# A two-layer graph convolution: who shifts the fetched keys, when they are fetched, and when the values are turned

### Which function is being tuned?

```python
def gcn_conv(x, W, b, src, dst, n):
    h = x @ W
    loops = jnp.arange(n, dtype=src.dtype)
    s = jnp.concatenate([src, loops])
    d = jnp.concatenate([dst, loops])
    deg = jax.ops.segment_sum(ones, d, num_segments=n)
    dis = jnp.where(deg > 0, jax.lax.rsqrt(jnp.maximum(deg, 1e-12)), 0.0)
    norm = dis[s] * dis[d]
    msgs = h[s] * norm[:, None]
    return jax.ops.segment_sum(msgs, d, num_segments=n) + b
...
src, dst = (edge_index[0], edge_index[1])          # 200,000 edges, 6,250 nodes
user_vec = user_emb[user_idx]
g = jax.nn.relu(gcn_conv(service_emb, W1, b1, src, dst, NUM_SERVICES))
g = gcn_conv(g, W2, b2, src, dst, NUM_SERVICES)
ctx = g[context_idx].reshape(context_idx.shape[0], -1)
x = jnp.concatenate([user_vec, ctx], axis=1)       # 512 x 128
return x @ fc_W + fc_b                             # 512 x 6,250
```

### What was edited?

The shift of the fetched keys moves from ScalarE (`relative`, one activation per chunk, woven between the evictions) to VectorE (one `tensor_scalar` per chunk inside `group_masks`). Group 2's four fetches are released after 1, 3, 5 and 7 filled pairs and group 3's after 10, 14, 18 and 22, counted from the start; the other groups keep their pace. In the first turn of the loop both halves of group 1's one-hots come ahead of group 2's masks, and group 2's picks stand at places 6 to 9 of group 1 instead of 2 to 5. The values turn at place 16 instead of 19, the copy stands at 17 instead of 20 and the product with W2 at 19 instead of 23.

```diff
 PACE = (-14, -8, -2, 4)
+FIRST_PACE = {2: (1, 3, 5, 7), 3: (10, 14, 18, 22)}
 LAG = 3
-RELATIVE_AT = ((3, 4, 5, 6), (4, 6, 8, 10))
-TURN_X, COPY_X, LINEAR_X = 19, 20, 23
+TURN_X, COPY_X, LINEAR_X = 16, 17, 19
...
-                    if g >= 2 and pairs_before(g - 2) + PACE[dd] > 0:
-                        pool.wait_ge(filled, pairs_before(g - 2) + PACE[dd])
+                    if g >= 2:
+                        pool.wait_ge(filled, FIRST_PACE[g][dd] if g in FIRST_PACE else pairs_before(g - 2) + PACE[dd])
...
-            act.wait_ge(low_set, 1)
-            for g in range(NG):
-                d, w = first_chunk(g), chunks_of(g)
-                ins = nc.scalar.mul(neg_low[:, d:d + w], low_key[:, d:d + w], -scale_of(g))
-            ins.then_inc(low_set, 1)
-            act.wait_ge(low_set, 2)
-
-            def relative(g, dd):
-
-                d = first_chunk(g) + dd
-                k, used = ring_at(g, dd)
-                tile = gath[:, k, :, :].rearrange("p q t -> p (q t)")
-                act.wait_ge(gat[k], 16 * NQ2 * (used + 1))
-                nc.scalar.activation(tile, tile, ACT.Identity, bias=neg_low[:, d:d + 1], scale=scale_of(g)).then_inc(clipped, 1)
...
-            for g in range(2):
-                for dd in range(chunks_of(g)):
-                    relative(g, dd)
...
-                    if g + 2 < NG and k in RELATIVE_AT[g > 0]:
-                        relative(g + 2, RELATIVE_AT[g > 0].index(k))
...
+            n_clipped = [0]
+
             def group_masks(g):
 
-                w = chunks_of(g)
+                w, scale = chunks_of(g), 2.0 ** (86 - (first_chunk(g) >> 23 - K_DCH))
                 k0, _ = ring_at(g, 0)
-                dve.wait_ge(clipped, fetched_before(g + 1))
+                for dd in range(w):
+                    d = first_chunk(g) + dd
+                    k, used = ring_at(g, dd)
+                    tile = gath[:, k, :, :].rearrange("p q t -> p (q t)")
+                    dve.wait_ge(gat[k], 16 * NQ2 * (used + 1))
+                    V.tensor_scalar(tile, tile, low_key[:, d:d + 1], scale, ALU.subtract, ALU.mult).then_inc(clipped, 1)
+                n_clipped[0] += w
+                dve.wait_ge(clipped, n_clipped[0])
...
                 if g + 1 < NG:
                     one_hots(g + 1, 0)
+                if g == 0:
+                    one_hots(1, 1)
                 if g + 2 < NG:
                     group_masks(g + 2)
                 if g:
                     post_split(g - 1)
-                if g + 1 < NG:
+                if g and g + 1 < NG:
                     one_hots(g + 1, 1)
...
-                    if g + 1 < NG and 2 <= k < 2 + chunks_of(g + 1):
-                        pick(g + 1, k - 2)
+                    late_pick = k - (6 if g == 1 else 2)
+                    if g + 1 < NG and 0 <= late_pick < chunks_of(g + 1):
+                        pick(g + 1, late_pick)
```

More of the change, by code:

```diff
@@ L124, in ring_at @@
     return n, len([k for k in range(g % 2, g, 2) if dd >= chunks_of(g) - chunks_of(k)])
-def scale_of(g):
-    return 2.0 ** (86 - (first_chunk(g) >> 23 - K_DCH))
 def tiles_of(g):
@@ L198, in gcn_kernel @@
         same_bf = sb("same_bf", [P, NH], BF16)
-        neg_low = sb("neg_low", [P, NH], F32)
         octal = sb("octal", [P, NH * GC, 8], I16)
@@ L349, in gcn_kernel @@
         gat = [sem(f"gat{k}") for k in range(RING)]
-        low_set = sem("low_set")
         clipped, masked, picked, fields, made1, hot_ready = map(sem, ("clipped", "masked", "picked", "fields", "made1", "hot_ready"))
@@ L727, in late_constants @@
                 V.scalar_tensor_tensor(out=same_block[:], in0=diff[:], scalar=-64.0, in1=same_block[:], op0=ALU.is_equal, op1=ALU.add)
-                V.tensor_tensor(low_key[:], low_key[:], unit_key[:], ALU.subtract).then_inc(low_set, 1)
+                link(V.tensor_tensor(low_key[:], low_key[:], unit_key[:], ALU.subtract))
             dve.wait_ge(edges_in, 64)
```

### What does the profiler show before the change?

The page is one execution under the profiler, slowest core; times in us unless marked ns, Lnnn a source line. Parts: engine busy times, 40 slices in busy tenths (PEclk is TensorE's granted clock), DMA queues, the critical chain, the costliest instruction groups (busy, mean ns, idle before and its releaser), DMA issues.

```text
span 842.2 us, 21488 instructions
## 1 busy us (share of the span) xinstructions
PE 586.9 (70%) x9442; PEld 550.0 (65%) x9442; DVE 648.8 (77%) x1262; ACT 437.9 (52%) x804; POOL 158.2 (19%) x128
## 2 busy tenths in 40 slices
PE   1212455575755663603499999999999998899598
PEld 0112455575755662503499999999999998899343
DVE  6999898989999998894999999999999211111286
ACT  0895488988898711113377777777777500000000
POOL 0200000000000002017545555555500000000400
PEclk9756678878777775555699999999999999999799
DMA  4000000000000000012154444444410399867177
GB/s 118 0 0 1 1 1 1 2 1 1 1 2 1 1 1 3 1 44 48 33 211 179 176 177 171 161 180 179 161 68 4 124 427 379 319 237 280 36 301 289
DMA packets 28225, 90.93 MB, mean 108 GB/s; under 512 B 18493, under 2 KB 20414, under 8 KB 25566
## 3 DMA queue, kind: packets, MB, share of 16 engines
q1 hardware_dynamic: 16126, 74.69, 22.6%
q0 software_dynamic: 3648, 6.69, 3.5%
q10 hardware_dynamic: 8352, 8.11, 2.8%
HBM read 45.31 MB, written 44.18 MB: 106 GB/s over the span
## 4 chain that ended last, share of the span: by engine, by line
PE 42%; DVE 35%; DMA 8%; ACT 6%; issue 4%; POOL 4%; POOLq 0%; SPq 0%; DVEq 0%
DVE arena L777 13%; DVE arena L778 13%; PE pp L1251 12%; PE pp L1234 11%; PE psY L1251 8%; DMA arena<-ordered_keys,window 6%; PE pp L1365 5%; POOL arena L528 4%; PE pp L1177 3%; ACT arena L574 3%; DVE arena L767 2%; DMA arena<-in_L_rec_edge_index_dram 1%; ACT arena L590 1%; ACT arena L588 1%; DVE arena L752 1%
## 5 line engine op out<-in xcount | busy, mean ns | idle before, releaser
L1234 PE MATMUL pp<-arena 128*128 128x128 fp8e4 x2401 | 190.5, 221 | 17.2 <-DVE arena L962 16.6
L650 ACT CAST arena<-pp 128x512 uint16<-128x512 f32 x307 | 170.8, 577 | 55.1 <-PE pp L1234 51.1
L574 ACT ACTIVATE arena<-arena,neg_word 128x520 fp8e4<-128x520 bf16 (+1 forms) x300 | 187.9, 728 | 0.0
L528 POOL DMA_INDIRECT arena<-ordered_keys,window x98 | 135.0, 1377 | 154.5 <-PE pp L1234 81.5
L1234 PEld LDWEIGHTS pp<-arena 128*128 128x128 fp8e4 x2401 | 150.6, 98 | 18.2 <-issue 17.8
L1251 PE MATMUL psY<-arena 128*128 128x96 bf16 x2401 | 150.8, 206 | 6.0 <-ACT arena L650 5.6
L777 DVE TENSOR_TENSOR arena<-arena 128x832 f32<-128x832 f32 (+2 forms) x153 | 133.5, 872 | 13.3 <-ACT arena L590 9.9
L1177 PE MATMUL pp<-ident,arena 128*128 128x128 f32 x234 | 49.1, 392 | 122.8 <-DVE arena L778 122.8
L778 DVE TENSOR_TENSOR arena<-arena 128x832 f32<-128x832 f32 (+2 forms) x153 | 133.0, 869 | 0.0
L1158 PE MATMUL psY<-arena 128*128 128x128 fp8e4 x1563 | 108.7, 235 | 31.6 <-DVE arena L767 31.6
L1158 PEld LDWEIGHTS psY<-arena 128*128 128x128 fp8e4 x1563 | 108.6, 143 | 32.3 <-issue 31.7
(11 more groups left out here) (178 smaller groups left out, 469.4 us busy)
## 6 DMA issues: line engine op xcount, KB each, us to landing
adjacency_spill<-arena SPq DMA_DIRECT2D x9, 3136.0 KB, 11.4
arena<-adjacency_spill SPq DMA_DIRECT2D x9, 3136.0 KB, 12.2
out_dram<-arena SPq DMA_DIRECT2D x12, 512.0 KB, 3.1
out_dram<-arena ACTq DMA_DIRECT2D x8, 512.0 KB, 3.4
arena<-in_L_rec_fc_W_dram SPq DMA_DIRECT2D x1, 3125.0 KB, 11.3
arena<-in_L_rec_fc_b_dram SPq DMA_DIRECT2D x1, 3125.0 KB, 12.8
out_dram<-arena ACTq DMA_DIRECT2D x4, 565.0 KB, 3.2
arena<-ordered_keys,window POOLq DMA_INDIRECT x98, 3.1
```

The costliest lines, as they stand in the source:

```text
L528: nc.gpsimd.indirect_dma_start(gath[:, k, q, :], None, ordered, bass.IndirectOffsetOnAxis(ap=window[:, q, d:d + 1], axis=0)).then_inc(gat[ ...
L574: ins = nc.scalar.activation(cols8[n % BUFS][:, 4 * u:4 * u + 4, 0:c1 - c0], high4[:, :, c0:c1], ACT.Sign, bias=neg_word[:, u:u + 1], satu ...
L650: nc.scalar.copy(adj16[g % SLOTS][:, m0 * P:m1 * P], bank(gp)[:, 0:(m1 - m0) * P]).then_inc(evicted, 1)
L1234: ins = MM(bank(gp)[:, (n - n0) // 2 * P:((n - n0) // 2 + 1) * P], src8[h][:, n - a, :], dst8[h][:, :, n - a, :], start=n % 2 == 0, stop=n ...
```

### How long did it take before?

| | before |
|---|---|
| median of 3 runs | 840.69 us (840.07 to 840.75) |
| the profiled execution | 844.06 us, its span 842.2 us |
| PE busy | 586.9 us, 70% |
| DVE busy | 648.8 us, 77% |
| ACT busy | 437.9 us, 52% |
| POOL busy | 158.2 us, 19% |

### What did the forecast say?

VectorE was taken as the bound, its group becoming 22.07 us: 840.7 + 5.5 for the groups + 3 for the start - 0.3 for the masks, about 848.9; predicted 848.5 us, range 842.5 to 852.5.

### What happened to the run time?

New time over old: 1.0111, so slower.

| | before | after |
|---|---|---|
| median (6 runs each) | 840.72 us (839.91 to 843.84) | 850.59 us (849.72 to 851.42) |
| ratio after to before | | 1.0111, 95% interval 1.0093 to 1.0129 |
| the profiled execution, its span | 844.06 us, 842.2 us | 850.15 us, 848.3 us |
| PE busy | 586.9 us, 70% | 591.1 us, 70% |
| DVE busy | 648.8 us, 77% | 661.3 us, 78% |

What follows compares the result with a forecast made beforehand.

Steps and rivals of the forecast that it cites:

- The path: In the thirteen groups between 390 and 668 us, VectorE, nearly level with TensorE before, becomes the bound.
- the two large terms: About 5.5 us lost by VectorE over nine or ten groups, and some 3 us that stays from the start.
- The size of the shifts: Four 128x256 shifts per group on VectorE: estimated 0.24 us each, with the wait for the last 1.05 us per group.
- What the change frees: In the groups, ScalarE's whole wait for key fetches (19.1 us in 436 to 608 us) goes, and waits behind it.
- TensorE's waits for evictions: TensorE's loads wait 5.9 us for evictions delayed by ScalarE, some 0.7 us in each of eight groups; this goes.
- VectorE's wait for the linear product: Turning at place 16 ends this VectorE wait, 0.62 us in one group and 0.59 in the next.
- The start: Second group's picks come four places later, fields begin near 421.2 instead of 418.0 us; some 3 us stays.
- The 0.3 us: The second group's masks gain 0.3 us, as the 0.51 us shift becomes a shorter one.
- The other side: Shifts overlap, VectorE's group stays at 20.9 us, late fields absorbed, 5.9 us waits gone: 835.5 us; faster by over 0.2%: 0.16.
- the late fields: At the start, the second group's fields beginning near 421.2 instead of 418.0 us; absorbed only in the 835.5 us case.

### Why was the prediction right?

The forecast was 848.5 us, a slowdown; measured were 850.59 against 840.72 us. The path and the two large terms were right. Some smaller steps were not, and their errors cancelled in part.

**The main cause: the four shifts make VectorE the bound.** The shifts are one operation on the fetched keys of each of a group's four chunks. Before the change VectorE worked 21.02 us in one group on its timeline, and a group took about 21.5 us; there was no room for one more microsecond on VectorE. The runs bear this out from both sides. With the shift moved to VectorE and nothing else changed the kernel took 847.5 us against 841.7, with 22.2 us a group. With the shifts left out of the changed kernel, and with them a part of the computation, it took 836.6 us, and the group 20.85 instead of 22.03 us. Over ten groups that accounts for 5.5 us of the 9.9 against before, and the ten groups with and without the shifts differ by 11.8 us (220.3 and 208.5).

**The size of the shifts was set too small, and the group came out right all the same.** The prediction estimated 0.24 us each and 1.05 us a group, interpolated from tensor_scalars of 96 and 384 integer columns. They took 1.30 us from the first to the masks. The step that was off is this price. The tensor_scalars it was taken from have two constants, while a shift takes one operand from a column in memory: a single one took 0.343 us (median) on 256 columns, while the masks of one chunk, as wide and with constants, took 0.29 before. That the column is the reason is likely and not shown, as no run varies it alone. That the group, forecast at 22.07 us, came to 22.03 is in part luck, since another instruction shrank: the eight tensor_scalars of the first half took 2.42 us in one group of after and 2.61 in one before. They take 2.23 us where GpSimd issues no fetch beside them, and a fetch issue that lay inside them before (537.40 to 538.35 us) now starts at 565.95, near their end.
The Trainium skill, "VectorE: DVE Perf Modes", in the section on the TRN2 errata, puts a VectorE operation from SBUF to SBUF at 58 cycles plus the columns over the mode's factor, at 0.96 GHz. By an estimate from that row 256 columns take 0.33 us at single and 0.19 at double speed. The trace's 0.343 is near the first, but the masks' 0.29 us fits neither, and the same section says that the row puts single operations too low; so at which speed the shifts ran stays open.

**What the change frees was freed, and was worth next to nothing.** The prediction took TensorE's waits for evictions (5.9 us) and VectorE's wait for the linear product (0.6 us a group) as gained and then let VectorE's group swallow them. In the trace of after both are gone, and TensorE waits 11.7 us for values at the turn (7.6 us of it between 436 and 608 us, where the 5.9 were). The early turn, to which the prediction gave the end of VectorE's wait for the product, was not what ended it: with only the shift moved, the turn still at 19, that wait was gone as well, probably because VectorE, with its longer group, then comes later. With the turn back at place 19 these waits went, the kernel took 850.4 us, and the same time appeared as waits for one-hots and for the split. A wait names the place where the slower engine is met, not the cause. What the early turn did gain with the shift on VectorE is 0.1 us a group by the traces (22.02 and 22.03 with it, 22.15 and 22.17 without).

**The start.** The fields are what VectorE makes of the edges that TensorE picks; the change puts the picks of the second full group four places later. Forecast: fields at 421.2 us and some 3 us that stay; measured: 420.93 and 2.8 us at the next group's one-hots. With the old order, picks and fetch pace put back, the kernel took 848.7 us, and the stretch from the first full group's multiply to the next one's fell from 22.93 to 20.45 us (20.19 before the change): the late picks and what goes with them cost 2.5 us. Every trace with the new start has 22.9 us or more there and every one with the old start 20.5 or less, whoever shifts. Which of order, picks and fetch pace does it was not tried apart; VectorE's 3.05 us of waiting for the picks is the idle time in that stretch. The 0.3 us that the shorter shift was to give to the second group's masks did not come: they started at 393.43 us, against 393.20 before, and the one-hots no earlier (404.84 and 404.79 us). By luck about as much came from elsewhere. TensorE began the second group at 410.49 instead of 410.81, as the eight tensor_scalars ahead of it took 2.23 us and not 2.61, with the fetches moved away from them.

**The other side.** As the strongest way to a faster kernel the prediction named a VectorE group of TensorE's 20.9 us with the late fields absorbed, and 835.5 us, without a working for the 20.9. With the shifts left out the group did take 20.85 us and the kernel 836.6. So the condition on the group was the right one, and with the shifts the kernel did not meet it. The other condition was not met even then: the start still took 22.93 us where it took 20.19 before, and the total came so near 835.5 because the missing shifts also gave 2.2 us ahead of the first full group.

**What it did not see:** the early turn was listed as a gain without a condition. In the kernel before, with the shift still on ScalarE, the turn at 16 alone cost 11 us (854.4 against 843.3). There ScalarE's evictions stand behind the third fetch of each group, which then meets a multiply of VectorE and the spill. With the shift on VectorE no eviction waits for a fetch, so the changed kernel is spared this. The two parts of the change do not add up: with the old start a group takes 21.48 us with neither, 22.54 with the early turn, 22.17 with the shift on VectorE and 22.02 with both. That is also why putting the shift back on ScalarE, with the early turn and the new order kept, gave 858.1 us and not a faster kernel.

Open stays the difference between the 9.9 us of the medians and the 8.4 us by which the two traces stand apart at the end of the adjacency stage. One trace each cannot place it: behind that point the trace of the kernel before took 2.3 us longer than that of after.

### What carries over to other kernels?

Where two engines run level, ask of a moved operation what it does to the period of the engine that receives it: here 1.3 us on an engine with 0.5 us to spare per group cost 5.5 us in ten groups, and the waits it removed elsewhere were worth next to nothing. When a wait grows, shift the waiting instruction before blaming its place: if the time comes back under another name, the cause is the engine waited for. And undoing one part of a change can land in a worse state than either version, so test a part alone and also without its cost, not only reverted.

### What did the runs show of the hardware that was not expected?

An engine that gets rid of a wait can slow others. In the kernel before with only the turn moved to place 16, the issue of a small indirect fetch on GpSimd took 0.94 us, and 4.20 us when it began 0.11 us into VectorE's multiply of 128x3200 from two bf16 operands in SBUF, which ran for 3.49 us. The Trainium skill, "SBUF — State Buffer", in the section on the two sides of SBUF, says that VectorE and GpSimd lock a shared port pair for a whole instruction, also where a VectorE operation has two SBUF inputs and the GpSimd operation reads SBUF. The trace agrees: the issue, 4.20 us, lasted until after the multiply, which ended at 505.41 us, and ended at 506.23. Such stretched issues stand in every kernel here, 3.94 us at the longest before and 4.07 in after. From 400 us on, every issue of over 2.4 us started inside one of the two large multiplies. Order matters: in after one began 0.11 us ahead of the multiply and took 1.01 us, and the multiply took its usual 3.35 us; in no trace here is a large multiply recorded as longer for an issue beside it, so in that direction the traces show no lock:

```profile
516.51 1.01 POOL L521 DMA_INDIRECT arena<-ordered_keys,window  x1 [0.31 <-issue]
516.62 3.35 DVE L941 TENSOR_TENSOR arena<-arena 128x3072 int32<-128x3072 bf16 x1
```

In the kernel with only the turn moved, a fetch of 64 KB per issue (128x128 f32) that set out with a 3.1 MB spill landed about 11 us after it, when the spill was through: ScalarE waited for it until 513.34 us. The median is 2.9 us over the fetches of that kernel whose landing the profile places. The late issue is not needed for this. In the kernel before, where the issue of such a fetch took only 1.29 us, 0.6 us ahead of the spill, it landed after 8.8 us:

```profile
496.97 1.29 POOL L528 DMA_INDIRECT arena<-ordered_keys,window  x1 [0.31 <-issue]
497.54 0.32 SPq L462 DMA_DIRECT2D adjacency_spill<-arena  x1
...
505.79 0.51 ACT L620 ACTIVATE arena<-arena,neg_low 128x256 f32<-128x256 f32 x1 [0.56 <-DMA arena<-ordered_keys,window]
```

How much the late issue adds to what the spill does was not tried apart.
